# The second expert layer by unordered pairs of experts, in groups of 128 tokens

## The chip, the core and the metric

The kernel runs on 1 core of a Trainium2 chip. The metric is the device time of one execution in microseconds (us). Engines are named as in the profile: PE (TensorE, matmuls), PEld (its weight loads), DVE (VectorE), ACT (ScalarE), POOL (GpSimd), SP (SyncE, which issues most DMAs). A name with q (PEq, SPq) is the engine's sequencer, which fetches instructions, computes register values, waits and issues.

## The reference

128 graphs of 64 nodes with 128 features, so 8192 tokens. Four residual steps: graph attention, a sparse expert layer (8 experts, 2 per token, hidden size 512), graph attention, a second expert layer (8 experts, hidden size 256). The second expert layer, which is what changes, is

```
xf = layernorm(x);  probs = softmax(xf @ gate_w + gate_b)
top2_vals, top2_idx = top_k(probs, 2)      # the two weights aren't renormalised
out = x + sum over e in top2_idx of  weight_e * (gelu(xf @ W1[e] + b1[e]) @ W2[e] + b2[e])
```

## The kernel before

Each layer L (0, 1) has two stages. `blocks(L)` runs 8 blocks of 1024 tokens: attention, layer norm, router. For each token and each of its two experts DVE computes a slot in the expert's list (`route`, `places`), and POOL scatters the token's row (f16 high and low part of the normalised features, token number, first expert: `ROW_W` = 130 words) into `row_buf[L]` (L446: 16 indirect DMAs of 128 rows a block). The tokens themselves with their two weights go to `x1_buf[L]`.

`groups(L)` then works through the lists in 71 groups of 256 rows (`NG`), each of one expert. SP reads a group's start row from a table into a register and loads the rows (L377, L378). PE transposes them (L593), multiplies by W1 (L607) and W2 (L621); every product is three f16 products (high*high, low*high, high*low). ACT copies the transposed rows (L786) and applies Gelu with b1 as bias (L793). DVE makes the high and low part of the hidden values (`split`, L1184, L1188) and adds b2 (`finish`, L1201). POOL scatters the results to `y_buf[L]` (L454: 2 indirect DMAs a group). The expert's number must be in a register, since it is part of each weight's address: `table_values` (L269) loads 10 of them with one TENSOR_LOAD at the start of a turn of 8 groups:

```
es = experts(SPAN * i, n if last else n + 2)
```

After `groups(1)` a last stage reads `x1_buf[1]` and `y_buf[1]` back, adds the two weighted results on DVE (L932) and writes the output (L415, L419, L429).

Every engine runs its own program in order; the order is written by hand, and engines meet at semaphores (`wait_ge`). PE's order in a group: transposes of group g+3, W1 of g+2, W2 of g.

## Time and profile before

| | |
|---|---|
| median of 3 runs | 975.75 us (975.1 to 978.6) |
| the profiled execution, its own time | 975.38 us |
| its span in the trace | 973.5 us |
| PE, PEld busy | 641.5 us, 547.3 us |
| DVE, ACT, POOL busy | 752.1 us, 480.3 us, 545.7 us |

The profile shows one execution. The stretches in the order of time: `blocks(0)`, `groups(0)` (from 246 us), `blocks(1)` (from 475 us), the last scatters of rows (702 to 732 us), `groups(1)` (to 928 us), the last stage. In row groups `x12` is a count of instructions, `[0.73 <-issue]` the idle time of the engine just before and what ended it.

### The profile page before, as it was taken

The numbers are of one execution on the slowest core, as the hardware profiler recorded it, in microseconds if no ns is written. First come the engines' busy times: TensorE is split into PE (matmuls) and PEld (weight loads), VectorE is DVE, ScalarE is ACT, GpSimd is POOL, SyncE is SP. The second block draws the span as 40 slices with busy tenths as digits, with TensorE's granted clock in tenths as the row PEclk, the third lists the DMA queues.
The fourth block names the chain that finished last, engine by engine and source line by source line (L and its number), as shares of the span: only waits on it lengthen the run. The fifth ranks groups of instructions, "written<-read, shape, count | busy, mean of one in ns | idle before, by whom it ended". The sixth has DMA issues, their size and how long they took to land.

```text
span 973.5 us, 23618 instructions
## 1 busy us (share of the span) xinstructions
PE 641.5 (66%) x6081; PEld 547.3 (56%) x6082; DVE 752.1 (77%) x2881; ACT 480.3 (49%) x1065; POOL 545.7 (56%) x544
## 2 busy tenths in 40 slices
PE   3767667550999999999077768777207777777400
PEld 2656556450899999998056557655206655555300
DVE  6688898763699999999468989997526778787458
ACT  2365665420677777776046655665205655555100
POOL 0017677676276776767200665666763777777700
PEclk9875775755899999999557776777558999999655
DMA  8283333232233332326524454332333333333899
GB/s 221 61 199 107 112 93 95 69 107 77 71 88 89 88 87 82 86 82 176 140 57 120 137 146 136 88 88 66 94 90 87 105 98 102 94 104 97 226 233 285
DMA packets 168828, 111.51 MB, mean 115 GB/s; under 512 B 30306, under 2 KB 157737, under 8 KB 168776
## 3 DMA queue, kind: packets, MB, share of 16 engines
q1 hardware_dynamic: 151496, 77.04, 30.7%
q0 software_dynamic: 17280, 33.87, 10.4%
q8 instruction: 21, 0.34, 0.1%
q14 instruction: 31, 0.25, 0.1%
HBM read 60.32 MB, written 52.36 MB: 116 GB/s over the span
## 4 chain that ended last, share of the span: by engine, by line
PE 34%; DVE 22%; issue 19%; POOL 13%; DMA 5%; ACT 5%; SPq 1%; POOLq 1%; DVEq 0%; ACTq 0%
PE bank L607 10%; PE bank L621 9%; POOL row_buf L446 7%; POOL y_buf L454 5%; PE bank L509 4%; DVE xin L932 3%; PE bank L490 3%; DVE stat L877 3%; DVE x1w L984 3%; PE bank L506 2%; ACT xn L682 2%; PE bank L526 2%; PE bank L593 2%; DMA y_buf<-g_y,g_dst 2%; PE bank L513 2%
## 5 line engine op out<-in xcount | busy, mean ns | idle before, releaser
L446 POOL DMA_INDIRECT row_buf<-pay,slot x256 | 253.8, 992 | 245.0 <-DVE slot L1053 165.7
L454 POOL DMA_INDIRECT y_buf<-g_y,g_dst x284 | 291.6, 1027 | 137.0 <-issue 89.0
L607 PE MATMUL bank<-g_xT,w 128*128 128x256 f16 x1278 | 168.1, 278 | 0.9 <-ACT g_xT L786 0.3
L786 ACT ACTIVATE g_xT<-bank 128x512 f16<-128x512 f16 x142 | 84.8, 598 | 168.5 <-PE bank L593 164.4
L607 PEld LDWEIGHTS bank<-g_xT,w 128*128 x1278 | 118.3, 99 | 19.6 <-issue 2.1
L593 PE MATMUL bank<-ident,g_in 128*128 128x128 f16 x568 | 57.3, 225 | 83.6 <-DMA g_in<-row_buf 70.0
L793 ACT ACTIVATE xn<-bank,b_cols 128x256 f32<-128x256 f32 x216 | 86.8, 474 | 23.0 <-PE bank L607 15.9
L621 PE MATMUL bank<-w,g_h 128*128 x1260 | 84.4, 219 | 18.6 <-DVE g_y L1201 18.6
L793 ACT ACTIVATE xt<-bank,b_cols 128x256 f32<-128x256 f32 x210 | 84.5, 474 | 14.6 <-PE bank L607 11.4
L621 PEld LDWEIGHTS bank<-w,g_h 128*128 128x128 f16 x1260 | 76.0, 98 | 27.2 <-issue 25.1
L593 PEld LDWEIGHTS bank<-ident,g_in 128*128 128x128 f16 x568 | 37.0, 100 | 93.2 <-issue 73.9
L1173 DVE TENSOR_SCALAR g_k<-g_in,grp_e 128x2 f32<-128x2 f32 x142 | 34.1, 240 | 43.9 <-DMA g_in<-row_buf 36.0
L682 ACT ACTIVATE xn<-xin,nmr,rstd 128x128 f32<-128x128 f32 x128 | 50.8, 480 | 31.4 <-DVE nmr L921 31.4
L932 DVE SCALAR_TENSOR_TENSOR xin<-yin,xin 128x128 f32<-128x128 f32 x160 | 43.7, 345 | 26.7 <-DMA yin<-y_buf 24.2
L509 PEld LDWEIGHTS bank<-to_score,xnT 128*128 128x128 f32 x256 | 49.6, 289 | 22.3 <-issue 22.3
L490 PE MATMUL bank<-cst,xn 128*128 128x128 f32 x128 | 31.9, 412 | 44.1 <-ACT xn L682 41.4
L1201 DVE SCALAR_TENSOR_TENSOR g_y<-bank,b_bc 128x256 f32<-128x256 f32 x142 | 59.5, 419 | 0.0
L509 PE MATMUL bank<-to_score,xnT 128*128 128x64 f32 x256 | 55.1, 385 | 0.0
L526 PE MATMUL bank<-h_sb,pair_eT 128*128 128x137 f32 (+1 forms) x256 | 52.2, 384 | 2.4 <-ACT pair_eT L672 2.4
L526 PEld LDWEIGHTS bank<-h_sb,pair_eT 128*128 128x128 f32 x256 | 49.1, 288 | 6.4 <-issue 4.0
L1198 DVE CAST g_dst<-g_row 128x2 uint32<-128x2 f32 x142 | 25.9, 182 | 33.4 <-DMA y_buf<-g_y,g_dst 33.1
L490 PEld LDWEIGHTS bank<-cst,xn 128*128 128x128 f32 x128 | 22.4, 208 | 48.3 <-ACT xn L682 37.6
(182 smaller groups left out, 1333.7 us busy)
## 6 DMA issues: line engine op xcount, KB each, us to landing
g_in<-row_buf SPq DMA_DIRECT2D x142, 130.0 KB
yin<-y_buf SPq DMA_DIRECT2D x24, 512.0 KB, 6.2
x_buf<-x1w SPq DMA_DIRECT2D x16, 520.0 KB, 4.6
xin<-x_buf SPq DMA_DIRECT2D x10, 520.0 KB, 4.4
y_buf<-g_y,g_dst POOLq DMA_INDIRECT x284
xin<-in_x_dram SPq DMA_DIRECT2D x8, 512.0 KB, 4.2
adj_in<-in_adj_dram SPq DMA_DIRECT2D x16, 256.0 KB, 3.2
row_buf<-pay,slot POOLq DMA_INDIRECT x256, 2.4
```

What stands on the lines that cost most here:

```text
L446: pool.indirect_dma_start(row_buf[L][:, :], bass.IndirectOffsetOnAxis(ap=slot[q][:, k, t:t + 1], axis=0), pay[q][:, t, :], None).then_inc( ...
L454: pool.indirect_dma_start(y_buf[L][:, :], bass.IndirectOffsetOnAxis(ap=g_dst[k][:, t:t + 1], axis=0), g_y[k][:, t, :], None, bounds_check= ...
L490: last = nc.tensor.transpose(bank[t // 4][:, (t % 4) * P:(t % 4 + 1) * P], src[:, t, :], ident)
L509: last = nc.tensor.matmul(bank[2][:, t * NODES:(t + 1) * NODES], xnT[:, t, :], to_score[:, 2 * L, :], start=False, stop=(t % 4 == 3), skip ...
L526: last = nc.tensor.matmul(att_tile[L][t], pair_eT[:, t, :], h_sb[:, t, H_AT:H_AT + att_w[L]], start=True, stop=True)
L593: last = nc.tensor.transpose(x_ps[q][:, hl, t * P:(t + 1) * P], rows16[:, t, hl * D:(hl + 1) * D], ident16[:, :])
L607: last = nc.tensor.matmul(dst, w[:, bass.ds(e * (2 * HID[L]) + (wp * HID[L] + c * P), P)], g_xT[q][:, xp, :], start=(m == 0), stop=(m == 2))
L621: last = nc.tensor.matmul(bank[5 + k % 2][:, t * D:(t + 1) * D], hid[:, hp, c, t * P:(t + 1) * P], w[:, bass.ds(e * (2 * HID[L]) + (2 * c ...
L682: last = nc.scalar.activation(dst[:, t, :], src[:, t, :], ACT.Identity, bias=nmr[:, t:t + 1], scale=rstd[:, t:t + 1])
L786: nc.scalar.activation(g_xT[q][:, :, :], x_ps[q], ACT.Copy).then_inc(s.gT_sb, 1)
L793: nc.scalar.activation(g_act[q][:, c, :], bank[2 * q + c // 2][:, (c % 2) * GRP:(c % 2 + 1) * GRP], ACT.Gelu, bias=b1_cols[L][:, bass.ds(e ...
L932: last = V.scalar_tensor_tensor(src[:, t, X_AT:X_END], y[k][:, t, :], src[:, t, k:k + 1], src[:, t, X_AT:X_END], ALU.mult, ALU.add)
```

## The change

Every token has one row, in the list of its unordered pair of experts (28 lists, `PAIRS`). The row is `row[q]`: the old 130 words and the token itself with its two weights, 260 words (`WIDE_W`). POOL scatters 8 times a block in place of 16. There are 91 groups (`NGP`) of 128 rows; each runs both experts of its pair. b1 and b2 come in as products of a 128-row constant with `b1_row`, `b2_row` (values in two rows, the rest zero), so Gelu is one instruction for a group. DVE's `finish` adds both weighted results to the token, and POOL scatters that straight to `out`: `x1_buf[1]`, `y_buf[1]` and the last stage are gone. The lists begin with 128 rows of padding each, written in `blocks(0)`. The group tables are made otherwise (`pair_tables`, with one matmul), constants for it in `pair_constants` after `split_first(0)`. Two expert numbers are loaded into PE registers per group, each by a TENSOR_LOAD of its own; ACT and DVE load none.

```diff
@@ SP, blocks(0) and pair_groups
-                    for LL in range(2):
-                        sp.dma_start(row_buf[LL][NE * CAP:ROWS, :].rearrange("(t p) w -> p t w", p=P),
-                                     pad_row[:, :].unsqueeze(1).to_broadcast([P, SPARE // P, ROW_W])).then_inc(spare_out, 16)
+                    sp.dma_start(row_buf[0][NE * CAP:ROWS, :].rearrange("(t p) w -> p t w", p=P),
+                                 pad_row[:, 0:ROW_W].unsqueeze(1).to_broadcast([P, SPARE // P, ROW_W])).then_inc(spare_out, 16)
+                    sp.dma_start(row_buf[1].rearrange("(l c) w -> c l w", c=CAPP)[0:PG, :, :],
+                                 pad_row[:, :].unsqueeze(1).to_broadcast([P, PAIRS, WIDE_W])).then_inc(spare_out, 16)
...
+                def load_group(g, k):
+                    r = sp.value_load(pair_tab[0:1, 2, bass.ds(g, 1)], min_val=0, max_val=PAIRS * CAPP - PG)
+                    sp.dma_start(p_in[k], row_buf[1][bass.ds(r, PG), :]).then_inc(s.g_loaded[k], 16)
@@ PE
+                def experts(g):
+                    return [table_values(mybir.EngineType.PE, pair_tab[0:1, k, :], g, 1, NE - 1)[0] for k in range(2)]
+                def up(g, k, es):
+                    wait_past(pe, s.act_done, g - 3)
+                    pe.wait_ge(s.gT_sb, g + 1)
...
+                    for m, e in enumerate(es):
+                        for c in range(NC[1]):
...
+                            for j, (wp, xp) in enumerate(((0, 0), (0, 1), (1, 0))):
+                                nc.tensor.matmul(dst, w[:, bass.ds(e * (2 * HID[1]) + (wp * HID[1] + c * P), P)],
+                                                 p_xT[k % 2][:, xp, :], start=(j == 0), stop=False)
+                            last = nc.tensor.matmul(dst, b1_row[:, bass.ds(e * HID[1] + c * P, P)], sx_row[:, :], start=False, stop=True)
+                def down(g, k, es):
...
+                    for m, e in enumerate(es):
+                        dst = bank[5 + k % 2][:, m * D:(m + 1) * D]
+                        nc.tensor.matmul(dst, sh_row[:, :], b2_row[:, bass.ds(e * D, D)], start=True, stop=False)
+                        for c in range(NC[1]):
+                            for j, (wp, hp) in enumerate(((0, 0), (0, 1), (1, 0))):
+                                last = nc.tensor.matmul(dst, hid[:, hp, m * NC[1] + c, :],
+                                                        w[:, bass.ds(e * (2 * HID[1]) + (2 * c + wp) * D, D)],
+                                                        start=False, stop=(c == NC[1] - 1 and j == 2))
+                def turn(i, last=False):
+                    n = PAIR_TAIL if last else DEEP
+                    es = [experts(DEEP * i + k) for k in range(2)]
+                    for k in range(n):
...
+                            to_feature_rows(k + 3, i)
...
+                            es.append(experts(g + 2))
+                            up(g + 2, k + 2, es[k + 2])
+                        down(g, k, es[k])
@@ ACT and DVE, a group
+                    nc.scalar.activation(p_xT[q], x_ps[q], ACT.Copy).then_inc(s.gT_sb, 1)
...
+                    nc.scalar.activation(p_act[k % 2], bank[k % 4][:, :].rearrange("p (c r) -> p c r", c=4),
+                                         ACT.Gelu, scale=1.0 / (S_X * S_W)).then_inc(s.act_done, 1)
+                    act.wait_ge(s.act_done, g + 1)
+                    nc.scalar.activation(p_h[k % AHEAD][:, 0, :, :], p_act[k % 2], ACT.Copy, scale=S_H).then_inc(s.hi_done, 1)
...
+                    V.scalar_tensor_tensor(p_h[k % AHEAD][:, 1, :, :], p_act[k % 2], S_H, p_h[k % AHEAD][:, 0, :, :],
+                                           ALU.mult, ALU.subtract).then_inc(s.h_split, 1)
...
+                    ch.did(V.scalar_tensor_tensor(p_y[a], y[:, 0:D], rows[:, ROW_W:ROW_W + 1], rows[:, ROW_W + X_AT:WIDE_W], ALU.mult, ALU.add))
+                    V.tensor_tensor(p_dst[a][:, :], rows[:, D:D + 1], twice[:, bass.ds(g, 1)], ALU.add)
+                    ch.wait()
+                    V.scalar_tensor_tensor(p_out[a], y[:, D:2 * D], rows[:, ROW_W + 1:ROW_W + 2], p_y[a], ALU.mult, ALU.add).then_inc(s.y_ready, 1)
@@ POOL, a group
+                        pool.indirect_dma_start(
+                            out[:, :], bass.IndirectOffsetOnAxis(ap=p_dst[k][:, 0:1], axis=0),
+                            p_out[k], None, bounds_check=N_TOK - 1, oob_is_err=False).then_inc(s.y_out[k], 16)
```

The first place is PE's queue in layer 1 where a turn of the loop begins. Before, L593 are transposes, L607 the W1 products of one chunk (128 hidden values) for 256 rows; the rows go from the turn's head into L607's second chunk:

```order
L649 ISA
L269 TENSOR_LOAD grp_ei
L589 ISA
L593 MATMUL bank<-ident,g_in 128x128 x4
L77 ISA
L602 REGISTER_ALU
L607 ISA
L607 MATMUL bank<-g_xT,w_1 128x256 x2
L607 ISA
L607 MATMUL bank<-g_xT,w_1 128x256
L607 ISA
L607 MATMUL bank<-g_xT,w_1 128x256 x2
```

Of the change, at the same place (pair_tab is the table of expert numbers, L712 the transposes):

```order
L769 ISA
L307 TENSOR_LOAD pair_tab
L307 ISA
L307 TENSOR_LOAD pair_tab
L307 ISA
L307 TENSOR_LOAD pair_tab
L307 ISA
L307 TENSOR_LOAD pair_tab
L709 ISA
L712 MATMUL bank<-ident,yin 128x128 x2
```

The one load of ten registers has become four loads of one each at the head of a turn.

The second place is PE's queue inside a turn of the change, from one group's transposes into its W1 products (L727) and the b1 product (L729):

```order
L712 MATMUL bank<-ident,yin 128x128 x2
L307 ISA
L307 TENSOR_LOAD pair_tab
L307 ISA
L307 TENSOR_LOAD pair_tab
L721 REGISTER_ALU
L727 ISA
L727 MATMUL bank<-g_xT,w_1 128x128 x2
L727 ISA
L727 MATMUL bank<-g_xT,w_1 128x128
L729 ISA
L729 MATMUL bank<-sx_row,b_row 128x128
```

Each group has two loads; of the four chunks of two experts each has three address computations (ISA) for four matmuls, where a chunk before had two for three matmuls of 256 columns.

The third place is PE's W2 products of one expert. Before (layer 1, both tiles of 128 rows; the `x7` are the last of tile 0 and all six of tile 1):

```order
L621 ISA
L621 MATMUL bank<-w_1,xnT 128x128 x2
L621 ISA
L621 MATMUL bank<-w_1,xnT 128x128
L621 ISA
L621 MATMUL bank<-w_1,xnT 128x128 x2
L621 ISA
L621 MATMUL bank<-w_1,xnT 128x128 x7
```

And of the change, one expert of the two of a group (L739 is the b2 product):

```order
L739 ISA
L739 MATMUL bank<-b_row,sh_row 128x128
L742 ISA
L742 MATMUL bank<-w_1,xnT 128x128 x2
L742 ISA
L742 MATMUL bank<-w_1,xnT 128x128
L742 ISA
L742 MATMUL bank<-w_1,xnT 128x128 x2
L742 ISA
L742 MATMUL bank<-w_1,xnT 128x128
```

Four address computations for twelve matmuls have become five for seven, twice a group.

## Rows read from the trace of the kernel before

**Rows 1.** Busy time by stretch: the windows view.
```profile
core 0: us, PE busy (x) PEld busy (x) DVE busy (x) ACT busy (x) POOL busy (x), PEclk, DMA share, GB/s
475.00:702.00 227.00, 150.87 (x896) 124.18 (x896) 187.83 (x881) 119.28 (x266) 108.75 (x110) 0.67 0.38 107
702.00:732.30 30.30, 0.00 (x0) 0.02 (x1) 9.58 (x35) 0.00 (x0) 18.49 (x19) 0.50 0.35 101
732.30:928.00 195.70, 139.68 (x1562) 107.82 (x1562) 141.54 (x426) 101.11 (x213) 141.48 (x142) 0.93 0.41 113
928.00:973.50 45.50, 0.00 (x0) 0.00 (x0) 34.50 (x128) 0.00 (x0) 0.00 (x0) 0.50 1.02 277
```

**Rows 2.** Groups of instructions by line, 739 to 926 us.
```profile
L454 POOL DMA_INDIRECT y_buf<-g_y,g_dst x141 | 140.5, 996 | 58.1 <-issue 39.9 <-DVE g_y L1201 18.2
L786 ACT ACTIVATE g_xT<-bank 128x512 f16<-128x512 f16 x68 | 40.6, 597 | 53.1 <-PE bank L593 50.9 <-issue 1.3
L1201 DVE SCALAR_TENSOR_TENSOR g_y<-bank,b_bc 128x256 f32<-128x256 f32 x71 | 30.0, 422 | 0.0
L793 ACT ACTIVATE xn<-bank,b_cols 128x256 f32<-128x256 f32 x70 | 29.4, 471 | 13.9 <-PE bank L607 10.3 <-DVE g_h L1188 3.5
L1188 DVE SCALAR_TENSOR_TENSOR g_h<-xn,g_h 128x512 f16<-128x512 f32 x18 | 12.9, 715 | 0.6
```

**Rows 3.** Timeline from the last slots to the first group of layer 1.
```profile
702.14 0.17 DVE L1053 CAST slot<-slot_f 128x16 uint32<-128x16 f32 x1
...
725.70 0.96 POOL L446 DMA_INDIRECT row_buf<-pay,slot  x1 [0.30 <-issue]
726.96 0.95 POOL L446 DMA_INDIRECT row_buf<-pay,slot  x1 [0.30 <-issue]
730.01 2.67 SPq L378 DMA_DIRECT2D g_in<-row_buf  x3
...
732.31 0.59 PE L593 MATMUL bank<-ident,g_in 128*128 128x128 f16 x4 [33.25 <-DMA g_in<-row_buf]
```

**Rows 4.** PE's address computations (FUSED_REGOPS, ALU_OP): the source view of L607, 247.0 to 248.2 us, and of L621, 264.0 to 265.4 us.
```profile
L607 PEldq FUSED_REGOPS  x10: 46/46/46, 247.0 to 248.1; - x10
L607 PE MATMUL bank<-g_xT,w x7: 421/421/421, 246.8 to 248.0; 128*128 128x256 f16 x7
...
L621 PEldq ALU_OP  x8: 32/32/32, 264.1 to 264.9; - x8
```

**Rows 5.** Register loads: the source view of L269, 733 to 735 us and whole, and of L377, 740 to 900 us (duration ns min/median/max).
```profile
L269 PEldq TENSOR_LOAD <-grp_ei x1: 557/557/557, 733.4 to 733.4; - x1
...
L269 PEldq TENSOR_LOAD <-grp_ei x20: 557/1154/1212, 245.7 to 896.6; - x20
...
L377 SPq TENSOR_LOAD <-grp_ri x64: 263/278/289, 740.1 to 899.0; - x64
```

**Rows 6.** The chain: layer 0's groups (inside a turn, two heads of turns), two landings.
```profile
283.26 1.34 PE bank L621 x24
...
286.13 1.34 PE bank L621 x24
...
300.11 1.48 PE bank L607 x12
...
324.34 1.41 PE bank L607 x12
...
726.96 2.27 DMA row_buf<-pay,slot
...
903.70 4.43 DMA y_buf<-g_y,g_dst
```

**Rows 7.** `blocks(0)`: SP's timeline, the DMA view, two windows (last: GB/s).
```profile
43.86 8.70 SPq L355 DMA_DIRECT2D row_buf<-pad_row  x2
52.95 4.30 SPq L282 DMA_DIRECT2D adj_in<-in_adj_dram  x1
...
63.55 0.39 SPq L294 DMA_DIRECT2D xin<-in_x_dram  x1
...
row_buf<-pad_row SPq DMA_DIRECT2D x2, 910.0 KB, 16.8
...
44.00:48.00 4.00, 4.00 (x22) 2.46 (x22) 3.20 (x21) 1.01 (x2) 0.00 (x0) 0.69 0.96 236
...
52.00:56.00 4.00, 1.21 (x6) 1.22 (x7) 3.86 (x23) 2.78 (x8) 0.00 (x0) 0.67 1.17 294
```

**Rows 8.** DVE's timeline before layer 0's first group and in `blocks(0)`.
```profile
70.27 0.69 DVE L944 SCALAR_TENSOR_TENSOR e_act<-e_sb 128x512 f32<-128x512 f32 x1 [1.07 <-ACT e_sb L716]
...
244.62 0.23 DVE L1173 TENSOR_SCALAR g_k<-g_in,grp_e 128x2 f32<-128x2 f32 x1 [15.77 <-DMA g_in<-row_buf]
```

**Rows 9.** DVE instructions of `blocks(1)` by line and shape.
```profile
L944 DVE SCALAR_TENSOR_TENSOR e_act<-e_sb 128x512 f32<-128x512 f32 x8 | 5.5, 687 | 8.9 <-ACT e_sb L716 8.9
L1047 DVE TENSOR_TENSOR hot_pos<-hot,pos 128x64 f32<-128x64 f32 x16 | 2.8, 218 | 0.0
```

More of the change, by code:

```diff
@@ L37 @@
 NO_TOKEN = 4 * N_TOK
+PAIRS = NE * (NE - 1) // 2
+PG = P
+NGP = N_TOK // PG + PAIRS - 1
+CAPP = N_TOK + PG
+WIDE_W = ROW_W + X_END
+FULL_W = ROW_W + TILE_W
+DEEP = 8
 AHEAD = 4
@@ L346, in step @@
                         load_x(L, n + 2, q)
-                    if not isinstance(n, int) or n >= 1:
+                    if L == 0 and (not isinstance(n, int) or n >= 1):
                         store(L, n - 1, (q + 1) % 2)
@@ new lines, in _ @@
+            blocks(0)
+            pe.wait_ge(stage_in, 32)
+            for e in range(NE):
+                for c in range(NC[0]):
+                    k = e * NC[0] + c
+                    last = nc.tensor.matmul(bank[0][:, k:k + 1], w_stage[:, e * HID[0] + c * P:e * HID[0] + (c + 1) * P],
+                                            vec_cols[:, V_B + e:V_B + e + 1], start=True, stop=True)
+            last.then_inc(bw_ps, 1)
+            groups(0)
+            blocks(1)
+            pair_groups()
@@ L819, in groups, with pair_groups, copy_x, gelu @@
                 turn(TURNS, last=True)
-            for L in range(2):
-                blocks(L)
-                groups(L)
+            def pair_groups():
+                s = SL[1]
+                x_ps = [bank[b][:, 0:PG].bitcast(F16).rearrange("p (h n) -> p h n", h=2) for b in (4, 7)]
+                def copy_x(g, q):
+                    act.wait_ge(s.gT_ps, g + 1)
+                    nc.scalar.activation(p_xT[q], x_ps[q], ACT.Copy).then_inc(s.gT_sb, 1)
+                def gelu(g, k):
+                    wait_past(act, s.h_split, g - 1)
+                    act.wait_ge(s.h_ps, g + 1)
+                    nc.scalar.activation(p_act[k % 2], bank[k % 4][:, :].rearrange("p (c r) -> p c r", c=4),
+                                         ACT.Gelu, scale=1.0 / (S_X * S_W)).then_inc(s.act_done, 1)
+                    act.wait_ge(s.act_done, g + 1)
+                    nc.scalar.activation(p_h[k % AHEAD][:, 0, :, :], p_act[k % 2], ACT.Copy, scale=S_H).then_inc(s.hi_done, 1)
+                load_table(ACT.Gelu)
+                act.wait_ge(s.tables, 1)
+                for k in range(2):
+                    copy_x(k, k)
+                gelu(0, 0)
+                copy_x(2, 0)
+                gelu(1, 1)
+                def turn(i, last=False):
+                    n = PAIR_TAIL - 2 if last else DEEP
+                    for k in range(n):
+                        if not last or k < n - 1:
+                            copy_x(DEEP * i + k + 3, (k + 1) % 2)
+                        gelu(DEEP * i + k + 2, k + 2)
+                with act.Fori(0, PAIR_TURNS) as i:
+                    turn(i)
+                turn(PAIR_TURNS, last=True)
+            blocks(0)
+            groups(0)
+            blocks(1)
+            pair_groups()
         @block.vector
@@ new lines, in pair_groups, with split, finish, turn @@
+            def pair_groups():
+                s = SL[1]
+                def split(g, k):
+                    dve.wait_ge(s.hi_done, g + 1)
+                    V.scalar_tensor_tensor(p_h[k % AHEAD][:, 1, :, :], p_act[k % 2], S_H, p_h[k % AHEAD][:, 0, :, :],
+                                           ALU.mult, ALU.subtract).then_inc(s.h_split, 1)
+                def finish(g, k, turn):
+                    rows, a = p_in[k], k % AHEAD
+                    wait_past(dve, s.y_out[a], 16 * (DEEP // AHEAD * turn + k // AHEAD))
+                    dve.wait_ge(s.g_loaded[k], 16 * (turn + 1))
+                    dve.wait_ge(s.y_done, g + 1)
+                    y = bank[5 + k % 2]
+                    ch.did(V.scalar_tensor_tensor(p_y[a], y[:, 0:D], rows[:, ROW_W:ROW_W + 1], rows[:, ROW_W + X_AT:WIDE_W], ALU.mult, ALU.add))
+                    V.tensor_tensor(p_dst[a][:, :], rows[:, D:D + 1], twice[:, bass.ds(g, 1)], ALU.add)
+                    ch.wait()
+                    V.scalar_tensor_tensor(p_out[a], y[:, D:2 * D], rows[:, ROW_W + 1:ROW_W + 2], p_y[a], ALU.mult, ALU.add).then_inc(s.y_ready, 1)
+                for k in range(2):
+                    split(k, k)
+                def turn(i, last=False):
+                    n = PAIR_TAIL if last else DEEP
+                    for k in range(n):
+                        if not last or k + 2 < n:
+                            split(DEEP * i + k + 2, k + 2)
+                        finish(DEEP * i + k, k, i)
+                turn(0)
+                with dve.Fori(1, PAIR_TURNS) as i:
+                    ch.loop(i, 1, DEEP)
+                    turn(i)
+                ch.looped(PAIR_TURNS - 1, DEEP)
+                turn(PAIR_TURNS, last=True)
@@ L1241 @@
+            blocks(0)
+            V.memset(h_sb[:, :, H_END:H_END + 1], 1.0)
+            ch.did(V.tensor_copy(tok_run[:, :], cst[:, C_TOK:C_TOK + TILES]))
+            group_tables(0)
+            split_first(0)
+            pair_constants()
+            groups(0)
+            blocks(1)
+            pair_tables()
+            split_first(1)
+            pair_groups()
 _INS = ['x', 'adj', 'L0_gnn_W', 'L0_gnn_a_src', 'L0_gnn_a_dst', 'L0_ffn_Wr', 'L0_ffn_br', 'L0_ffn_ln_g', 'L0_ffn_ln_b',
```

402 lines of the change are left out of this document (276 added, 126 removed).

## Prediction

> **What bounds it now.** I read the windows view first, cut at the stages [rows 1]. Layer 1's expert work is three stretches: 30.3 us from the last slots to the first group, in which PE does nothing; 195.7 us of groups; 45.5 us of the last stage, in which PE, ACT and POOL do nothing and the DMA engines are full (share 1.02). In the groups no engine is full by busy time (POOL 141 of 196, PE 140, DVE 142). The groups by line tell more [rows 2]: POOL's 141 scatters take 996 ns each, and most have only "issue", 0.30 us, ahead of them, so two cost 2 x 1.27 = 2.54 us; 195.7/71 = 2.76 us is what a group takes. POOL is the first limit there, PE and DVE stand close under it. In the gap before it POOL's scatters of rows are the chain [rows 3]: the last slots are ready at 702.3, the last of POOL's scatters starts at 726.96, its rows are down 2.3 us later [rows 6], SP loads from 730.01, PE starts at 732.31. The change takes work from POOL and DMA at all three places, and gives it to PE. So the question is what PE's queue can issue.
>
> [...]
>
> [...]
> **Sum of the group stage.** 91 x 2.64 = 240; waits 91 x 0.2 = 18; loads 230 x 0.60 = 138; heads of turns (branch) 12 x 0.5 = 6. Together 402 us, 4.4 us a group, against 195.7 before. No other engine comes near 4.4: ACT has a copy of half the old size (under 0.6), Gelu and the scaling of 512 columns (0.6 each) [rows 2], so 1.8; DVE has 0.72 for the low part [rows 2] and two additions of at most 0.42, 1.7 with small steps; POOL one scatter, 1.27. They are hidden under PE. Loads of rows run up to 8 groups ahead. What waits on PE's latency (the hidden values of g, made two groups earlier) is ready.
>
> **What starts earlier.** POOL scatters 8 times a block, and no longer lags when the last slots come: 0.4 + 7 x 1.27 us, and the landing 2.3, put the rows down at 713.9 in place of 729.3. The tables (some 6 us) and the weights (5 us) end before. PE starts at 716.9: -15.4 us.
>
> **blocks(1).** DVE is busy 188 of 227 us [rows 1]. Its new operations have 224 columns where they had 64: by the rows of 64 (218 ns) and 512 (687 ns) [rows 9] 0.17 us more each, three of them, less one of the two `hot_pos`, and three small ones more: I say +0.6 us a block, +5 us in all, bounds 0 and 8. PE's rank products grow too (some 0.5 us a block), in a place where PE waits for ACT.
>
> **blocks(0): padding.** One of two DMAs of 910 KB becomes one of 3.7 MB. Before, SP's issue of the two and of the load behind took until 57 us, and they were down 16.8 us after issue [rows 7]. 2.8 MB more at some 260 GB/s (236 and 294 in two windows [rows 7]) are 11 us more in the queue. The load of x for block 3, issued at 63.55 just behind, is needed at 70.27 [rows 7, 8] and would come at 75 to 78. I take +5, bounds 0 and 11.
>
> **pair_constants** (some 13 us on DVE) lies in DVE's idle 15.77 us ahead of layer 0's first group [rows 8]: 0. Without that cover it would be 13.
>
> **End.** The last stage is gone: -45.5. From PE's last product to the end: DVE 0.9, POOL 1.0, landing up to 4.4 [rows 6]: 6 us.
>
> Sum: 716.9 + 5 + 5 + 402 + 6 = 1135 us of span, and 1.9 more around it (975.38 to 973.5) gives **1137 us**. The profiled execution is 0.4 us under the median of the runs, so nothing has to be shifted.
>
> **Rivals.**
> - *The queue is hidden; the engines decide (faster).* If address steps and loads were run while the array works, a group would take the largest of PE 1.8, ACT 1.8, DVE 1.7, with handovers 2.1 us: 91 x 2.1 = 191, so 727 + 191 + 6 = 924, time 926 us. It decides from 2.64 us a group down: (973.5 - 733)/91. For it: the matmuls of L621 run without a stop in layer 0 [rows 6]. Against: there they have 8 address steps for 24 matmuls, not 22 for 32, and the cost of a load is open to see. Chance 0.06.
> - *Address steps hidden, loads not.* Then a group is 1.8 + 230 x 0.60/91 = 3.3 us; 300 us; time 1036. For it: 0.113 us is also just two matmuls' time. Against: the spacing is the same with one matmul between, and at 421 ns a matmul [rows 4]. 0.10.
> - *Dearer than forecast.* The array, fed 1.8 of 4.4 us, is granted the lower clock (0.67 in `blocks(1)`, 0.93 in the groups before [rows 1]), a matmul then takes twice 56 ns, 3.6 us a group, more than the 2.64 of the address steps, and part of that isn't caught up while loads run: 0.3 us a group, 27 us; with loads at the upper bound (+32) 1196. 0.12.
> - *The forecast's own case*, 1093 (loads 0.27: -34; padding and blocks free: -10) to 1190: 0.72.
>
> **Numbers.** Range 1075 to 1190; it leaves out the first rival, most of the second, and the end of the third. A measurement of this kernel tells about 0.5% from no change. Faster 0.06, within 0.5% 0.01, slower 0.93.
>
> **What would show it.** PE's first group at 727 us and its last near 1129; L307 TENSOR_LOAD x230 at 0.3 to 0.5 us; FUSED_REGOPS of L727 every 0.124 us; ACT idle some 2.5 us a group, ended by PE; POOL idle after each scatter, for DVE's result; no idle time of PE ended by ACT, DVE or DMA. Wrong if the spacing of L727's address steps is under 0.1 us, or if loads overlap the matmuls behind them; in `blocks(0)`, if DVE waits for xin at about 70 us much longer than 5 us.

## The result, and the profile after it

The changed kernel takes 1119.39 us, the median of 4 runs (1116.97 to 1121.16), beside 975.42 for the kernel before on the same chip: a ratio of 1.147 [1.145, 1.150]. The forecast was 1137 us in 1075 to 1190. The profiled execution has a span of 1115.1 us.

The windows view of the changed kernel, cut at its own stages (blocks(1), the gap, the pair groups, the end); the columns are those of [rows 1]:

```profile
core 0: us, PE busy (x) PEld busy (x) DVE busy (x) ACT busy (x) POOL busy (x), PEclk, DMA share, GB/s
475.00:707.40 232.40, 155.42 (x896) 130.27 (x896) 192.30 (x889) 120.52 (x266) 55.14 (x56) 0.66 0.32 94
707.40:723.20 15.80, 1.58 (x2) 0.52 (x3) 8.63 (x35) 0.00 (x0) 8.07 (x8) 0.50 0.23 78
723.20:1103.70 380.50, 285.75 (x2912) 223.93 (x2912) 121.41 (x361) 146.34 (x273) 85.97 (x89) 0.91 0.15 43
1103.70:1115.10 11.40, 0.04 (x1) 0.00 (x0) 0.74 (x3) 0.00 (x0) 2.44 (x3) 0.58 0.01 0
```

Beside [rows 1] the gap ahead of layer 1's groups is 15.8 us and was 30.3 (30.2 by the timelines), the last stage of 45.5 us is gone, and the groups take 380.5 us in place of 195.7: 4.18 us a group. In that stage DVE is busy for a third of the time, ACT for 38%, POOL for a quarter, and PE for three quarters. PE's busy time overstates its work: below, a product counts as busy for 227 ns, while products fed without a stop follow each other in 56 ns [rows 6]. What PE waits for has to be read from its queue.

The start of the stage in the timeline (slots, the last of POOL's eight scatters, SP's loads of rows, PE's first transposes), which answers to [rows 3]:

```profile
707.40 0.17 DVE L1266 CAST slot<-slot_f 128x8 uint32<-128x8 f32 x1
...
717.57 1.03 POOL L487 DMA_INDIRECT row_buf<-row,slot  x1 [0.30 <-issue]
...
720.94 3.64 SPq L441 DMA_DIRECT2D yin<-row_buf  x4
723.21 0.37 PE L712 MATMUL bank<-ident,yin 128*128 128x128 f16 x2 [10.34 <-DMA yin<-row_buf]
```

The row scatter shown is the last of eight. They begin 1 us after the slots, since POOL has nothing left from earlier blocks (it stood idle for 8.8 us before the first), and the last ends at 718.6 in place of 727.9.

PE's queue: the source view of L307, the register loads, of the whole run, and of L727, the W1 products, in 1.4 us of one group (duration ns min/median/max, first and last start):

```profile
L307 PEldq TENSOR_LOAD <-pair_tab x230: 294/303/429, 724.2 to 1097.3; - x115
...
L727 PE MATMUL bank<-g_xT,w x12: 219/227/314, 801.2 to 802.5; 128*128 128x128 f16 x12
L727 PEldq FUSED_REGOPS  x8: 46/46/46, 801.1 to 802.4; - x8
```

There are 230 loads, as counted, and one takes 303 ns (median). The address steps of a group's W1 part, 8 of L727 here and 4 more of the b1 product between them, span 1.3 to 1.4 us: 0.12 us each, the spacing of [rows 4]. The group's two waits stand in the same queue: the one with a register's value (L721) starts at 801.05 and the step behind it at 801.14, the one for an event (L736) at 802.67 and the step behind it at 802.78, so 0.09 and 0.11 us, the 0.2 of the sum. In the first stretch of [rows 4] the steps start 0.124 us apart (0.139 once), with one product between two of them as with two, and the products 0.213, so there it was the array that fell behind; the ALU_OP of the second start 0.113 apart.

PE's timeline, the first transposes of five groups in a row, the fourth of them at the head of a turn:

```profile
748.56 0.27 PE L712 MATMUL bank<-ident,yin 128*128 128x128 f16 x2
...
752.29 0.27 PE L712 MATMUL bank<-ident,yin 128*128 128x128 f16 x2
...
755.92 0.27 PE L712 MATMUL bank<-ident,yin 128*128 128x128 f16 x2
...
761.93 0.28 PE L712 MATMUL bank<-ident,yin 128*128 128x128 f16 x2 [1.98 <-issue]
...
766.31 0.42 PE L712 MATMUL bank<-ident,yin 128*128 128x128 f16 x2
```

Inside a turn a group takes 3.6 to 4.0 us (3.82 on average), over a head 6.0 to 6.4, mostly 6.2, and the group after a head 4.4.

The waits view, 740 to 1080 us (who waited for what: us in total, times, the longest):

```profile
POOL out_dram L501 <- DVE g_y L1515: 245.4, 77, 5.5
DVE g_h L1502 <- ACT g_h L955: 127.1, 40, 5.3
ACT xn L952 <- PE bank L729: 89.9, 41, 2.5
ACT xt L952 <- PE bank L729: 84.3, 41, 2.3
PEld bank L727 <- issue: 78.2, 82, 1.1
PE bank L727 <- ACT g_xT L947: 59.9, 72, 1.0
```

Read from the top it is a chain that ends at PE: POOL waits for DVE, DVE for ACT, ACT for PE, and PE's weight loads for nothing the profile shows ("issue"), that is, for PE's own queue. The last row looks like a wait for ACT. Here is one such place in the timeline, with the ACT instruction named:

```profile
804.10 0.27 PE L712 MATMUL bank<-ident,yin 128*128 128x128 f16 x2
...
804.41 0.39 ACT L947 ACTIVATE g_xT<-bank 128x256 f16<-128x256 f16 x1 [0.18 <-PE bank L712]
...
805.22 0.35 PE L727 MATMUL bank<-g_xT,w 128*128 128x128 f16 x3 [0.85 <-ACT g_xT L947]
```

ACT's copy ends at 804.80, and PE goes on at 805.22, 0.42 us later. The group's two register loads stand in PE's queue just there, and in the run that takes them out (loads per turn, below) PE has no wait for L947 left between 740 and 880 us.

### The profile page after: what moved, and what is told of

Its sections match the earlier page's. It is cut to its first block, busy times and chain, and to the rows that moved or that the text cites. A ratio compares the mean times of both kernels' runs of the same rounds, so it can differ in the third digit from the quotient of the medians.

```text
span 1115.1 us, 27825 instructions
## 1 busy us (share of the span) xinstructions
PE 796.4 (71%) x7433; PEld 671.9 (60%) x7434; DVE 712.1 (64%) x2737; ACT 527.1 (47%) x1125; POOL 433.2 (39%) x429
## 4 chain that ended last, share of the span: by engine, by line
PE 55%; DVE 19%; issue 12%; ACT 7%; POOL 4%; DMA 2%; SPq 1%; POOLq 0%; DVEq 0%; ACTq 0%
PE bank L727 10%; PE bank L655 8%; PE bank L669 8%; PE bank L742 8%; PE bank L729 4%; PE bank L556 3%; POOL row_buf L487 3%; ACT g_xT L947 3%; PE bank L739 3%; PE bank L537 3%; DVE row L1175 3%; DVE stat L1036 3%; DVE xin L1120 2%; PE bank L553 2%; PE bank L573 2%
## 5 line engine op out<-in xcount | busy, mean ns | idle before, releaser
L487 POOL DMA_INDIRECT row_buf<-row,slot x192 | 193.3, 1007 | 295.6 <-DVE slot L1266 165.5
L501 POOL DMA_INDIRECT out_dram<-g_y,p_dst x91 | 88.4, 971 | 299.7 <-DVE g_y L1515 282.1
L727 PE MATMUL bank<-g_xT,w 128*128 128x128 f16 x1092 | 135.2, 240 | 71.0 <-ACT g_xT L947 65.2
L496 POOL DMA_INDIRECT y_buf<-g_y,g_dst x142 | 151.3, 1065 | 77.9 <-issue 46.7
L727 PEld LDWEIGHTS bank<-g_xT,w 128*128 x1092 | 81.6, 103 | 100.1 <-issue 88.1
L655 PE MATMUL bank<-g_xT,w 128*128 128x256 f16 x852 | 107.2, 277 | 0.5 <-issue 0.3
L729 PE MATMUL bank<-sx_row,b_row 128*128 128x128 f16 x364 | 88.4, 243 | 0.1
L655 PEld LDWEIGHTS bank<-g_xT,w 128*128 x852 | 81.0, 99 | 10.9 <-issue 1.1
L906 ACT ACTIVATE g_xT<-bank 128x512 f16<-128x512 f16 x71 | 42.4, 598 | 88.5 <-PE bank L641 87.2
L947 ACT ACTIVATE g_xT<-bank 128x256 f16<-128x256 f16 x91 | 34.9, 384 | 52.3 <-PE bank L712 48.6
L556 PEld LDWEIGHTS bank<-to_score,xnT 128*128 128x128 f32 x256 | 45.9, 270 | 21.0 <-issue 21.0
L669 PE MATMUL bank<-w,g_h 128*128 x840 | 52.8, 219 | 0.9 <-DVE g_y L1434 0.9
```

Of the source, the lines that this page charges most:

```text
L487: pool.indirect_dma_start(row_buf[L][:, :], bass.IndirectOffsetOnAxis(ap=slot[q][:, k, t:t + 1], axis=0), pay[q][:, t, :] if L == 0 else r ...
L496: pool.indirect_dma_start(y_buf[:, :], bass.IndirectOffsetOnAxis(ap=g_dst[k][:, t:t + 1], axis=0), g_y[k][:, t, :], None, bounds_check=TOP ...
L501: pool.indirect_dma_start(out[:, :], bass.IndirectOffsetOnAxis(ap=p_dst[k][:, 0:1], axis=0), p_out[k], None, bounds_check=N_TOK - 1, oob_i ...
L556: last = nc.tensor.matmul(bank[2][:, t * NODES:(t + 1) * NODES], xnT[:, t, :], to_score[:, 2 * L, :], start=False, stop=(t % 4 == 3), skip ...
L655: last = nc.tensor.matmul(dst, w[:, bass.ds(e * (2 * HID[L]) + (wp * HID[L] + c * P), P)], g_xT[q][:, xp, :], start=(m == 0), stop=(m == 2))
L669: last = nc.tensor.matmul(bank[5 + k % 2][:, t * D:(t + 1) * D], hid[:, hp, c, t * P:(t + 1) * P], w[:, bass.ds(e * (2 * HID[L]) + (2 * c ...
```

## The experiments

The first seven runs are of the changed kernel with one or two edits; the last three change more and build on each other, and their fences show only the lines that matter here. "Stage" is from PE's first transposes of layer 1's groups to its last product, 380.5 us in the changed kernel. Ratios are to the kernel before.

**Loads per turn.** The 230 loads become 26 of up to ten registers, two at the start and two at the head of each of 12 turns:

```
-                    es = [experts(DEEP * i + k) for k in range(2)]
+                    es = experts(DEEP * i, n if last else n + 2)
...
-                            es.append(experts(g + 2))
```

> The changed kernel, with the expert numbers loaded ten at a time and once a turn (two TENSOR_LOADs for 8 groups in place of 20). In the changed kernel's trace a load of one register with its address step takes 0.463 us of PE's queue, 230 of them 106 us. Theory (PE's sequencer sets the group's time, every load stops it): 24 loads of ten at about 1.33 us are 32 us, so 74 us less: 1045 us. Rival (the group's time is the array's, or the hand-over between engines; loads run beside it): no change, 1119 us.

Measured: 1055.49 us, ratio 1.083 [1.080, 1.085]; the stage is 319.9 us, 60.6 shorter. PE's timeline, groups inside a turn and over a head:

```profile
860.51 0.27 PE L712 MATMUL bank<-ident,yin 128*128 128x128 f16 x2
...
863.40 0.27 PE L712 MATMUL bank<-ident,yin 128*128 128x128 f16 x2
...
870.57 0.39 PE L712 MATMUL bank<-ident,yin 128*128 128x128 f16 x2 [4.11 <-issue]
```

and the two loads of the head between, in the source view of L307, 863 to 871 us:

```profile
L307 PEldq TENSOR_LOAD <-pair_tab x2: 1097/1755/2413, 866.7 to 868.0; - x2
```

Without loads in it a group takes 2.89 us: the 2.64 of 22 address steps and 0.2 of waits, as forecast. So inside a turn the loads cost what their length and steps say. The stage's gain is 13 us under the 74 expected (the time's is 10 under), because I had put a head's two loads of ten at 1.33 us each. At every head looked at the first takes 1.1 to 1.2 us and the second 2.4, so that over a head a group takes 7.2 us, 4.3 more than inside a turn. Why the second takes twice as long wasn't tried.

**No biases.** The b1 and b2 products and their six address steps a group are left out:

```
-                            last = nc.tensor.matmul(dst, b1_row[:, bass.ds(e * HID[1] + c * P, P)], sx_row[:, :], start=False, stop=True)
...
-                        nc.tensor.matmul(dst, sh_row[:, :], b2_row[:, bass.ds(e * D, D)], start=True, stop=False)
```

> The changed kernel without the products of b1 and b2 in layer 1 (the biases are left out of the result): 26 matmuls a group in place of 32 and 16 address steps in place of 22. Theory (address steps at 0.124 us each set the time): 6 x 0.124 x 91 = 68 us less, 1051 us. Rival (the array sets it, 56 ns a matmul): 31 us less, 1088 us.

1045.32 us, ratio 1.072 [1.067, 1.077]; the stage is 310.2 us, 70.3 shorter: 0.77 us a group for 6 steps, 0.129 each.

**More matmuls under the same steps.** Here 16 more matmuls a group use a weight address that is already there (the second of each three products is added three times):

```
-                            for j, (wp, xp) in enumerate(((0, 0), (0, 1), (1, 0))):
+                            for j, (wp, xp) in enumerate(((0, 0), (0, 1), (0, 1), (0, 1), (1, 0))):
```

> The changed kernel with the high-weights times low-part product run three times in place of once, under the same address step (the result counts that part three times): 48 matmuls a group in place of 32, the address steps and loads as they are. Theory (the array is hidden behind the sequencer): 0 to 15 us more, since 48 x 0.056 = 2.7 us is still under the 4.2 us of a group: 1119 to 1134 us. Rival (the array sets the time): 16 x 0.056 x 91 = 82 us more, 1201 us.

1123.68 us, ratio 1.152 [1.149, 1.155]; the stage is 7.8 us longer. The array does half as much work again for 2% of the stage, so it isn't the bound. Its clock isn't the bound of the stage either: from 740 to 1080 us the granted clock is 0.90 here and 0.92 in the changed kernel, and half as much work again at that clock hardly shows. This and the run before tell a step's price from a product's: six steps with their products are worth 70 us, sixteen products without a step 8.

**Constants in place of registers.** Every group uses experts 0 and 1: no loads and no address steps, the same products, all else as it was:

```
-                    return [table_values(mybir.EngineType.PE, pair_tab[0:1, k, :], g, 1, NE - 1)[0] for k in range(2)]
+                    return [0, 1]
```

> The changed kernel with experts 0 and 1 for every group in layer 1 (the result uses the wrong weights there): the same matmuls, but no loads of registers and no address steps on PE. Theory (PE's sequencer is the whole of the slowdown): a group falls to what the engines need, PE 1.8, ACT 1.7, DVE 1.7, so about 2.0 us, stage 187 us in place of 380: 926 us, under the kernel before. Rival (hand-overs between the engines or DMA latency have a large part): over 1000 us.

906.74 us, ratio 0.930 [0.927, 0.932], 19 us under the 926 expected; the stage is 167.1 us, 1.84 a group on average and 1.79 in a row of groups. The windows view, 740 to 880 us:

```profile
740.00:880.00 140.00, 140.00 (x2511) 140.00 (x2509) 105.18 (x314) 117.37 (x236) 88.16 (x79) 1.00 0.37 104
```

PE is busy for all of it at a granted clock of 1.00: with the queue out of the way the array is the bound, at 56 ns (1.79/32) for each of its 32 products and transposes. No product has a FUSED_REGOPS or ALU_OP in the trace (L728 and L743 are its W1 and W2 products); those of the changed kernel came with the addresses that depend on a register. The 213 us between this kernel and the changed one are what addresses and loads cost; with constant addresses (and so the wrong weights) the rest of the change is 7% faster than the kernel before.

**Loads kept, steps gone.** Constants again, but loads stay, and b2's product alone keeps its address (two steps a group). Loads whose values nothing uses any more are gone from the built program: 182 are left, two in six of a turn's eight groups and four at its head.

```
-                                nc.tensor.matmul(dst, w[:, bass.ds(e * (2 * HID[1]) + (wp * HID[1] + c * P), P)],
+                                nc.tensor.matmul(dst, w[:, m * (2 * HID[1]) + (wp * HID[1] + c * P):m * (2 * HID[1]) + (wp * HID[1] + c * P) + P],
```

> The changed kernel with experts 0 and 1 for all products of layer 1 but b2's (the result uses the wrong weights there); the expert numbers are still loaded for each group and used for the address of b2 (two address steps a group in place of 22, two loads). It asks whether a load alone stops the array. If PE's sequencer runs ahead of the array far enough, its own sum (2 loads 0.93, 2 steps 0.25, waits 0.2: 1.4 us) hides under the array's 1.8: a group 2.0 us, 930 us. If each load drains the array first, the two add: 2.9 us a group, some 1010 us.

932.06 us, ratio 0.954 [0.949, 0.958]. PE's timeline over a head, and on:

```profile
861.55 0.28 PE L712 MATMUL bank<-ident,yin 128*128 128x128 f16 x2
...
864.84 0.28 PE L712 MATMUL bank<-ident,yin 128*128 128x128 f16 x2 [1.34 <-issue]
...
869.49 0.28 PE L712 MATMUL bank<-ident,yin 128*128 128x128 f16 x2
...
871.33 0.28 PE L712 MATMUL bank<-ident,yin 128*128 128x128 f16 x2
```

A group with two loads takes 1.83 or 1.84 us. The turn's two groups without loads take 1.87 and 1.79 (from 874.98 us on), and with none at all a group took 1.79. Here the queue needs two loads of 0.463 and two steps, some 1.4 us with the waits, less than the array's 1.8: the loads are all but hidden. They show at the heads of turns, with 1.4 us more over the head and 1.0 more in the group behind it (864.84 to 867.66). Over 12 turns that is most of the 31 us by which the stage, 198.2 us, is longer than with no loads. So a load is not dear in itself: two add 0.04 us to a group here, and 0.93 in the changed kernel (3.82 us, and 2.89 with loads per turn), where the queue is already the slower of the two.

**No filling of b1_row and b2_row**:

```
-                for row16, src in ((b1_row, flat_y[0][0:2, 0:NE * HID[1]]), (b2_row, flat_y[1][0:2, 0:NE * D])):
...
-                    ch.did(V.tensor_scalar(row16[0:2, :], src, S_W, None, ALU.mult))
...
-                    last = V.scalar_tensor_tensor(row16[0:2, :], src, S_W, tmp, ALU.mult, ALU.subtract)
```

> The changed kernel without the filling of b1_row and b2_row in pair_constants (layer 1's biases are zero in the result). In the changed kernel two of POOL's scatters of rows at 231 to 236 us take 1.74 and 2.73 us in place of 0.96, just while DVE fills these rows, and layer 0's first group starts at 248.1 in place of 244.7. Theory (DVE's instructions hold POOL's off): all scatters there are near 0.96 again and the first group starts 2.6 us earlier, near 245.5. Rival (the scatters are late for another reason, such as the DMA of the padding): unchanged, 248.

This bears on the start. In the changed kernel layer 0's first group begins at 248.1 us, 40.6 us after the last slot of blocks(0); before it was 35.5. POOL's timeline of the changed kernel:

```profile
230.05 0.96 POOL L487 DMA_INDIRECT row_buf<-row,slot  x1 [0.30 <-issue]
231.31 1.74 POOL L487 DMA_INDIRECT row_buf<-row,slot  x1 [0.30 <-issue]
233.36 2.73 POOL L487 DMA_INDIRECT row_buf<-row,slot  x1 [0.30 <-issue]
```

and DVE's at the same time, where the first and third step of filling b1's row stand:

```profile
230.94 1.22 DVE L1102 TENSOR_SCALAR b_row<-yin 2x2048 f16<-2x2048 f32 x1
...
232.97 2.28 DVE L1106 SCALAR_TENSOR_TENSOR b_row<-yin 2x2048 f16<-2x2048 f32 x1
```

Two scatters take 1.74 and 2.73 us in place of 0.96 while DVE fills the rows. Without the filling the scatters around that time are these:

```profile
231.81 1.02 POOL L487 DMA_INDIRECT row_buf<-row,slot  x1 [0.30 <-issue]
233.13 0.96 POOL L487 DMA_INDIRECT row_buf<-row,slot  x1 [0.30 <-issue]
234.40 0.96 POOL L487 DMA_INDIRECT row_buf<-row,slot  x1 [0.30 <-issue]
```

and the interval from the last slot to the first group is 36.1 us. But the first group starts at 248.6 us, just where the rival said, since the last slot itself came at 212.5 us in place of 207.5. The time is no shorter either (1121.59 us, one run): from the last scatter of layer 0's results to layer 1's last slots this kernel took 240.4 us, where all others took 234.2 to 236.8. Between the kernels run here the last slot of blocks(0) falls anywhere from 206.5 to 212.5; why, for that and for the 240.4, no run was made to tell. So neither the time nor the first group's start can show 3 us. The traces can, if the intervals are sorted by how many of POOL's scatters stand behind the last slot. With the filling it is 40.4 to 40.6 us where 24 follow, and 37.8 to 38.0 where 22 do (23 in one kernel), at 1.27 us each; without the filling, in this kernel and the one before, 22 follow and it is 36.1 and 35.5. So of the 5.0 us between the changed kernel and the one before, 2.5 are two more scatters behind the slot and no price of the filling. The kernels with the filling have two or three long scatters at 231 to 237 us (1.2 to 2.7 us each), together 1.8 to 2.5 us longer than 0.96 each. Long scatters go with the filling; their price is some 2 us.

**Loads per turn and no biases together:**

```
-                    es = [experts(DEEP * i + k) for k in range(2)]
+                    es = experts(DEEP * i, n if last else n + 2)
...
-                            last = nc.tensor.matmul(dst, b1_row[:, bass.ds(e * HID[1] + c * P, P)], sx_row[:, :], start=False, stop=True)
```

> Both at once, loads of ten once a turn and no products of b1 and b2 in layer 1 (the biases are left out of the result). Theory (loads and address steps are queued one behind the other and add up): 74 + 68 = 142 us less, 977 us, as the kernel before. Rival (once the loads are gone the array takes over and the second step gains little): 1010 us or more.

987.95 us, ratio 1.011 [1.008, 1.015]; the stage is 250.0 us, 130.5 shorter, where the two single gains add up to 130.9. Both come out of one queue. The time is 11 us over the 977 expected, for the same heads as in the run of the loads alone.

**Groups of 256 rows.** Nothing is left out from here on. A group has twice the array's work under the same addresses:

```
-PG = P
+PG = 2 * P
...
+                        for t in range(2):
...
+                            for c in range(NC[1]):
+                                for j, (wp, hp) in enumerate(((0, 0), (0, 1), (1, 0))):
+                                    last = nc.tensor.matmul(dst, hid[:, hp, m * NC[1] + c, t * P:(t + 1) * P],
```

> Pair groups of 256 rows in place of 128 (59 groups in place of 91), with the expert numbers loaded ten at a time per turn; everything is still computed. A group then has 16 matmuls of 256 columns, 28 of 128 and 4 transposes, worth 64 of 128 columns, and about 22 address steps and 2 waits. Own theory (the sequencer's steps hide where the array's work is larger, as in the run with constant addresses and loads): array 64 x 0.056 = 3.6 us, sequencer some 3.1 with its share of the loads, so a group is 3.6 to 3.8 us and the stage 212 to 224 us; the time 945 to 960 us, under both kernels. Rival (address steps add to the array's time wherever weights are addressed by a register): 3.6 + 2.6 = 6.2 us a group, 366 us, time some 1100 us. Second rival (array at 3.6 us, but two scatters a group of POOL, 2.5 us, and ACT's and DVE's doubled work with their handovers become the limit at over 4.2 us a group): 250 us and 985 or more.

982.50 us, ratio 1.007 [1.005, 1.009]: neither rival, and yet 22 us over the forecast; the stage is 244.9 us, 21 over. PE's timeline inside a turn and over a head:

```profile
824.97 0.39 PE L721 MATMUL bank<-ident,yin 128*128 128x128 f16 x4
...
828.50 0.39 PE L721 MATMUL bank<-ident,yin 128*128 128x128 f16 x4
...
835.61 0.40 PE L721 MATMUL bank<-ident,yin 128*128 128x128 f16 x4 [3.41 <-issue]
```

A group takes 3.53 us, under the 3.6 of the sum, but at the heads two loads of ten (1.1 and 2.6 us) let the array stand for up to 3.4 us, 20 us in seven heads, which a mean of loads over a turn had hidden from me. The group after a head adds to this. Two of them in the windows view:

```profile
902.75:906.50 3.75, 3.75 (x47) 3.28 (x48) 0.32 (x1) 2.66 (x5) 1.47 (x2) 1.00 0.28 72
934.90:940.20 5.30, 5.30 (x49) 4.21 (x50) 0.25 (x1) 2.59 (x5) 1.45 (x2) 0.68 0.26 71
```

Both have the same products. Where the granted clock stays at 1.00 behind PE's pause the group takes 3.8 us, and where it falls (0.68 on average, 0.50 from 935.3 to 938.7 us) 5.3. Four of six heads are of the second kind, another 7 us.

The last slot came at 712.3 us, 5 late. 28 padding transfers now stand in SP's last steps of blocks(1), but 4 of the 5 us were there before them: layer 0's last scatter came at 475.9 in place of 471.9. From there to the last slot it took 236.4 us, within the 234.2 to 236.8 of all kernels but one. So the padding isn't shown to cost anything there.

**Two registers in one load, padding earlier.**

```
+                    return table_values(mybir.EngineType.PE, pair_tab[0:1, :, :].rearrange("p k g -> p (k g)"), 2 * g, 2, NE - 1)
```

> The groups of 256 rows, with two things changed; everything is still computed. (1) The two expert numbers of a group stand side by side in the table and are loaded by one load of two registers a group, in place of two loads of ten at the head of each turn. In the run before this one a group took 3.53 us inside a turn and PE stood still 3.3 to 3.4 us at each of seven heads of turns. (2) The 28 padding transfers are issued two in four groups of layer 0 (32 in all, four of them a second time), in place of SP's last steps of blocks(1), where the last slot came 5 us later than in the changed kernel. Own theory (a load holds the sequencer, and shows only as far as the sequencer falls behind the array): a group's queue is 22 x 0.12 + 0.2 + 0.557 + 0.18 = 3.6 us, as much as the array's 3.53, so 59 x 3.6 + a few = 216 to 222 us in place of 238, and the start 5 us earlier: 955 to 965 us, under the kernel before. Rival (a load lets the array run dry whatever its length, so that its 0.74 us stands beside the 3.53): 4.27 us a group, 252 + some, 990 us or more. Rival for the padding (it slows layer 0's loads of rows): layer 0's groups take over 2.95 us.

976.81 us, ratio 1.0005 [0.999, 1.002] (12 runs). The last slot is at 706.2 us, but layer 0's last scatter came at 470.6, and from there it took 235.6 us, 0.8 less than before the padding was moved; so most of those 6 us isn't the padding's. A group inside a turn takes some 3.75 us, 0.22 more than with its loads at the head, and a head adds 1.4 to 1.6 in place of 3.6, and 0.7 in the group behind it. The time is 12 us above the range expected, and the stage, 241.6 us, 20 above: 0.15 us over 3.6 in each of 59 groups, and the heads.

**Loads elsewhere in the queue.**

```
-                    es = [experts(DEEP * i + k) for k in range(2)]
+                    es = experts(DEEP * i, 3)
...
-                            es.append(experts(g + 2))
                             up(g + 2, k + 2, es[k + 2])
+                            if k + 3 < (n if last else n + 2):
+                                es += experts(g + 3, 1)
```

> The run before this one with its loads elsewhere in PE's queue; everything is still computed. Before, a group's load of two registers stood between four transposes of 128 columns and the group's first W1 product, and the array ran dry there for about 0.2 us (a group took 3.75 us, 3.53 without loads); now it stands behind the W1 and b1 products of 256 columns, 0.109 us each, ahead of the W2 products. At the head of a turn one load of six registers stands in place of two loads of two and one more behind the next transposes. Own theory (a load is hidden by the products that wait in front of the array, and these are worth twice as long where they have 256 columns): 3.53 to 3.6 us inside a turn, some 1 us less at each of 7 heads; the stage 10 to 18 us shorter, 959 to 968 us, ratio 0.98 to 0.99. Rival (the queue as a whole, 3.6 to 3.75 us of steps and loads in a group, sets the pace wherever the load stands): 3.75 us in a turn again, and only the heads gain: 970 to 975 us.

968.45 us, ratio 0.9915 [0.989, 0.994], 0.9% under the kernel before; the stage is 233.7 us, 8 shorter. PE's timeline inside a turn and over a head:

```profile
906.31 0.39 PE L720 MATMUL bank<-ident,yin 128*128 128x128 f16 x4
...
910.13 0.39 PE L720 MATMUL bank<-ident,yin 128*128 128x128 f16 x4
...
913.83 0.39 PE L720 MATMUL bank<-ident,yin 128*128 128x128 f16 x4
...
917.90 0.39 PE L720 MATMUL bank<-ident,yin 128*128 128x128 f16 x4 [0.37 <-issue]
```

The time lies between the two forecasts, 0.5 us over my range and 1.5 under the rival's, so the traces have to decide. Inside a turn it is 3.75 us again: the rival's statement holds, and my own falls. Between these two places it made no difference where the load stands; steps, waits and load together, 22 x 0.124 + 0.2 + 0.74 = 3.67 us, are more than the array's 3.53, which fits a queue that sets the pace. The gain came at the heads, which add 0.3 us in place of 1.4 to 1.6: there one load of six (0.83 us) took the place of three of two (0.54 each).

## Why the prediction was right, step by step

- **What bounds the stage: right.** Steps 22 x 0.12 us a group, 240 us in all: 2.89 us a group without loads (with 0.2 of waits) against 2.84 forecast. The rival that the queue is hidden fell with the first run. Of the rival with the lower clock a small part is left, at the heads (next point).
- **The register loads: the mis-sized term.** I took 0.42 us for a load of one register, the middle of 0.27 and 0.56, and the rows show 0.303; with its two steps 0.463 in place of 0.60, so 106 us in place of 138. That alone would put the stage at 370 us. It took 380.5. The loads and the branch at the heads are as counted (6.2 - 3.8 = 2.4 us): four loads of 0.463, and 0.48 us for the branch (0.27) and two steps with it (0.12 and 0.09). Some 5 of the 10 us between are spread over the groups, 3.82 us each where the terms give 3.77. Some 4 lie behind the heads: the group after one takes 0.6 us more, and the next gets 0.2 back, ten times. After every head of a turn the trace shows the granted clock lowered, as in the windows view of one such group:

```profile
796.05:800.50 4.45, 3.60 (x33) 3.17 (x34) 0.00 (x0) 1.61 (x3) 0.97 (x1) 0.50 0.13 33
```

The traces show the granted clock at two levels, 0.50 and 1.00: at 0.50 products fed without a stop follow each other in 0.107 us, at 1.00 in 0.056. Over the ten such groups the mean granted clock is 0.50 to 0.76, after PE had stood for some 2 us. So the third rival's mechanism is there, at a small part of its 27 us. The clock is not all of it: with two registers in one load and groups of 256 rows, the group after a head is 0.7 us longer at a granted clock of 1.00 too. How the 4 us divide wasn't tried.
- **Start of layer 1's groups: right.** 15.8 us from the last slots in place of 30.2: -14.4 for -15.4.
- **blocks(1): +1.4, not +5.** From the last scatter of layer 0's results to the last slots it took 234.2 us before and 235.5 after (235.0 to 236.8 in the kernels of the experiments, 240.4 in one). An operation of 224 columns is 0.38 us, as the interpolation said; I had counted all of them in full, though DVE waits for ACT in every block (8.9 us in eight in [rows 9]), and such a wait takes in what comes later. That this is where the other 3.6 us went is argued from the rows, not tried.
- **Padding: about 0, not +5.** The 3.7 MB took 24 us to land, but the step from there to the path was misread. The third `e_act`, at 70.27 us [rows 8], doesn't need the load of x: it waits for ACT's `e_sb`, which waits for PE. The x loaded at 63.55 is read at 73.38 (L877) at the earliest, and it had landed 3.8 us after its issue. In the changed kernel this `e_act` comes at 71.00, 0.7 later, while the two before it and the one after are 1.6 to 2.2 us sooner than in the kernel before. So one block was held up by some 2 us, and no engine waited for a DMA from 44 to 110 us. The windows view of the stretch ahead of it, before and after:

```profile
64.40:70.30 5.90, 5.90 (x38) 4.36 (x37) 4.38 (x32) 1.86 (x4) 2.07 (x2) 0.78 0.65 192
64.40:70.30 5.90, 5.90 (x26) 4.27 (x26) 2.92 (x20) 0.60 (x1) 3.02 (x3) 0.50 1.10 265
```

  The granted clock is 0.50 where it was 0.78, and twice eight products ahead of `e_sb` (L509 before, L556 after) take 1.9 us where they took 1.1. The block was late by PE's clock, and the next had the time back. Whether the padding has anything to do with the clock wasn't tried.
- **pair_constants: some +2, not 0.** DVE's idle time did cover it (10.6 us, 227.2 to 237.8). But I asked only what hides DVE's work, and not whom it slows: POOL's scatters ran beside it, on the path, and two of them took 2.5 us more (1.74 and 2.73 for 0.96). Layer 0's first group began 3.4 us later than before, of which the filling explains these 2.5, and its last scatter started 3.9 us later (471.89 for 467.96). Those 3.9, the 1.4 of blocks(1) and the -14.4 give the start at 723.2, where 726.9 was forecast.
- **End: 11.4 us, not 6.** The last scatter ends 1106.74 - 1103.7 = 3.0 us after PE, as counted. Then comes a term that I had not listed. The source view of L139, the kernel's close, on POOL and SP:

```profile
L139 POOLq DRAIN  x1: 9645/9645/9645, 1105.3 to 1105.3; - x1
L139 SPq COMPARE_BRANCH  x1: 38/38/38, 1108.0 to 1108.0; - x1
```

SP has seen the last rows land by 1108.0, and POOL's closing drain holds the span until 1114.9. Before, POOL's drain ran from 925.0 us for 5.7 us, beside the last stage, which hid it.

The terms that were off: loads -32, heads and rest of the stage +10, start of the stage -3.7, end +5.4. From 1135 they give 1115, the span measured; the two large ones have opposite signs, so the total was nearer than its parts. That the error came out at 18 us and not at 32 is luck in this sense.

## What to carry to other kernels

Where a loop takes weights by a register's value, count the address steps (0.12 us each here) and register loads (0.463 us for one register, with its two steps) of PE's queue beside the array's work, each group on its own and the head of a turn on its own. Here two loads cost a group 0.04 us where the queue's sum was under the array's (1.83 us for 1.79), and 0.93 where it was over (3.82 for 2.89). Look at the granted clock behind a pause of PE as well (5.3 us a group at 0.68, 3.8 at 1.00). Enlarge what one address serves (rows in a group) before you shorten the queue (with loads per turn, 256 rows in place of 128 took the stage from 319.9 to 244.9 us), and never average a load at a loop's head over the turn (20 us in seven heads here). For work put into an engine's idle time ask too who runs beside it on the path (two scatters took 2.5 us more here).

## What the runs showed of the hardware that was not expected

- A register load on PE took 303 ns for one register, 0.54 us for two, 0.83 us for six, 1.1 us for ten: one load of ten is far cheaper here than ten of one (3.0 us). But of two loads of ten in a row the second took 2.4 us in the run with loads per turn, and 2.6 with groups of 256 rows; why stays open.
- The group behind a pause of PE can run at the lower clock: 5.3 us at a granted clock of 0.68 beside 3.8 us at 1.00 for the same products, in one trace (groups of 256 rows).
- POOL's indirect DMAs took 1.74 and 2.73 us in place of 0.96 beside DVE's filling of two-partition rows, and 1.0 again without it. That they share something was not tested further.
- POOL's closing drain held the span some 8 us beyond its last scatter with groups of 128 rows (9.4 to 10.0 us long in all eight kernels with them). With groups of 256 rows it was 5.5 us long in all three and didn't: in the last of them the last scatter started at 963.76 us and the span ended at 966.5. What sets it stays open.
